# Diagonal blocks of a causal attention streamed only as far as the mask needs, with one head's row blocks mirrored over the column tiles

### What does this kernel compute?

```python
A1 = jnp.where(causal, jnp.einsum('bhnd,bhmd->bhnm', Q1, K1) * scaling, -jnp.inf)
A2 = jnp.where(causal, jnp.einsum('bhnd,bhmd->bhnm', Q2, K2) * scaling, -jnp.inf)
attn = jax.nn.softmax(A1, axis=-1) - lam * jax.nn.softmax(A2, axis=-1)
O = jnp.einsum('bhnm,bhmd->bhnd', attn, V)
```

### What does the change do?

In a diagonal block the column tile that holds row block b of 32 rows needs only 32(b+1) of the 128 columns. The matmuls of the maximum pass now end there, and those of the scores start there. The tiles are thereby unequally long, so the two maps of the second head are laid in reverse over the column tiles (row block 3 on tile 0, and so on), maps are taken in the order 0, 2, 1, 3, and within a unit the tile that is free first by a running count is issued first. A semaphore is now raised by each tile's last matmul, and consumers wait for four. The reversed head needs a mirrored causal mask for VectorE, a mirrored identity for turning the maxima, value rows projected in mirrored order, and on GpSimd a multiply of the bf16 pairs with a mirrored 0/1 mask in place of half of the select. PSUM left unwritten by a score matmul must hold old scores; where it last held output sums, the whole block is written.

```diff
+MAP_ORDER = (0, 2, 1, 3)
+def taken(c0, c1):
+    if c1 - c0 == MAPS:
+        return slice(0, MAPS), [(c, c) for c in MAP_ORDER]
+    if c1 - c0 == 2:
+        return slice(c0 // 2, MAPS, 2), [(c0 // 2 + 2 * k, k) for k in range(2)]
+    return slice(MAP_ORDER[c0], MAP_ORDER[c0] + 1), [(MAP_ORDER[c0], 0)]
+def mirrored(c):
+    return c // 2 == 1
...
# plan(), the model that fixes the order
-            now += w / 2.4 + matmul
+            now += (w - (48 * (what[3] - what[2]) if holds_diagonal(what) else 0)) / 2.4 + matmul
...
-            now += w / 2.4 + matmul
+            now += (w - (48 * (what[2] - what[1]) if masked(j) else 0)) / 2.4 + matmul
...
-                    pool = max(pool, act + 250) + 650
+                    pool = max(pool, act + 250) + 1000
...
# GpSimd, mask
-                    nc.gpsimd.affine_select(out=probs[slot][:, :, 0:P], in_=probs[slot][:, :, 0:P], compare_op=ALU.is_ge,
-                                            fill=0.0, base=0, pattern=[[0, MAPS], [1, P]],
-                                            channel_multiplier=-1).then_inc(s_mask, 1)
+                    nc.gpsimd.affine_select(out=probs[slot][:, 0:2, 0:P], in_=probs[slot][:, 0:2, 0:P], compare_op=ALU.is_ge,
+                                            fill=0.0, base=0, pattern=[[0, 2], [1, P]], channel_multiplier=-1)
...
+                    nc.gpsimd.tensor_tensor(out=probs[slot][:, 2:4, 0:P].bitcast(I32), in0=probs[slot][:, 2:4, 0:P].bitcast(I32),
+                                            in1=keep.unsqueeze(1).broadcast_to([P, 2, P]), op=ALU.mult).then_inc(s_mask, 1)
...
# VectorE, maxima
-                    for c in range(c0, c1):
-                        here = slice((c - c0) * w, (c - c0 + 1) * w)
+                    for c, k in places:
+                        here = slice(k * w, (k + 1) * w)
...
-                                                              in1=causal[:, BANK - w:BANK], scale=1.0, scalar=-3.0e38,
...
+                                                              in1=(causal2 if mirrored(c) else causal)[:, BANK - w:BANK], scale=1.0,
...
# TensorE, value projection
-                    nc.tensor.matmul(dst[:, 0:2 * DH * H], xT[:, t * P:(t + 1) * P], wv[:, :],
-                                     start=True, stop=True).then_inc(s_vproj, 1)
+                    heads_of = wv[:, :].rearrange("p (g h d) -> p g h d", g=GB, h=2)
+                    for h in range(2):
+                        for j in range(COLS):
+                            b = t * P + 32 * (COLS - 1 - j if h else j)
+                            at = dst[32 * j:32 * (j + 1), h * DH * H:(h + 1) * DH * H].rearrange("p (g d) -> p g d", g=GB)
+                            last = nc.tensor.matmul(at, xT[:, b:b + 32], heads_of[:, :, h, :], start=True, stop=True)
+                    last.then_inc(s_vproj, 1)
...
# TensorE, the passes
+            lanes = [0] * COLS
+            sums_in = [[[False] * BANK for j in range(COLS)] for k in range(NRING_B)]
+            def in_turn(columns):
+                at = 0
+                for j in sorted(range(COLS), key=lambda j: (lanes[j], columns[j])):
+                    at = max(at, lanes[j])
+                    lanes[j] = at + columns[j]
+                    yield j
...
# maximum pass
-                for c in range(c0, c1):
-                    at = (c - c0) * (z - a)
-                    for j in range(COLS):
-                        last = nc.tensor.matmul(ring_a[idx % NRING][32 * j:32 * (j + 1), at:at + z - a],
-                                                operand(q_op, first_q, g, ROWS, c, i * P + 32 * j, i * P + 32 * (j + 1)),
-                                                operand(k_op, first_k, g, ROWS, c, a, z), start=True, stop=True)
-                last.then_inc(s_afill, 1)
+                places = taken(c0, c1)[1]
+                for c, k in places:
+                    rows = [COLS - 1 - j if mirrored(c) else j for j in range(COLS)]
+                    cols = [z - a - (P - 32 * (b + 1) if holds_diagonal(unit) else 0) for b in rows]
+                    for j in in_turn(cols):
+                        q0, at = i * P + 32 * rows[j], k * (z - a)
+                        last = nc.tensor.matmul(ring_a[idx % NRING][32 * j:32 * (j + 1), at:at + cols[j]],
+                                                operand(q_op, first_q, g, ROWS, c, q0, q0 + 32),
+                                                operand(k_op, first_k, g, ROWS, c, a, a + cols[j]), start=True, stop=True)
+                        if (c, k) == places[-1]:
+                            last.then_inc(s_afill, 1)
...
# scores (likewise, from the other end)
+                    skip = [32 * b if a == P * s else 0 for b in rows]
+                    skip = [0 if any(sums_in[idx % NRING_B][j][at:at + skip[j]]) else skip[j] for j in range(COLS)]
+                    for j in in_turn([z - a - x for x in skip]):
...
# products with the values
-                for c in range(MAPS):
+                for c in in_turn([4 * (z - a)] * COLS):
```

More of the change, by code:

```diff
@@ L393, in build @@
 def build(nc, X, XT, WqT, WkT, WvT, WoT, lq1, lk1, lq2, lk2, rms, Wg, W1, W2, c_ident, c_causal, c_same, c_before,
-          c_weight, c_step, out):
+          c_weight, c_step, c_causal2, c_ident2, c_keep, out):
     parts_dram = nc.dram_tensor("parts", (2, 3, G * MAPS * DH, N), BF16).ap()
@@ L417, in build @@
         causal = sb("causal", [P, BANK])
+        causal2 = sb("causal2", [P, BANK])
+        identb2 = sb("identb2", [P, P], BF16)
         same = sb("same", [P, P])
@@ L470, in build, with m_part @@
         m_neg = sb("m_neg", [P, MAPS * NT])
-        m_parts = sb("m_parts", [P, 2, MAPS * NT], BF16)
+        m_parts = sb("m_parts", [P, 2, 3 * MAPS * NT], BF16)
+        m_half = MAPS * NT // 2
+        def m_part(r):
+            return m_parts[:, r, :].rearrange("p (h z) -> p h z", z=3 * m_half)[:, :, 0:m_half]
         mT = sb("mT", [2 * MAPS * NT, P], BF16)
@@ L492, in build @@
         cmp2 = sb("cmp2", [P, P])
+        keep = cmp[:, 2, :].bitcast(I32)
         scan = sb("scan", [P, P])
@@ L527, in build @@
         s_masks = sem("s_masks")
+        s_causal2 = sem("s_causal2")
+        s_mirror = sem("s_mirror")
         s_lam = sem("s_lam")
@@ L674, in _ @@
                 sp.dma_start(*first_k_rows(1, r)).then_inc(s_half[1], 16)
+            sp.dma_start(identb2[:, :].bitcast(I32), c_ident2).then_inc(s_mirror, 16)
+            sp.dma_start(keep, c_keep).then_inc(s_mirror, 16)
             for m, v in enumerate((lq1, lk1, lq2, lk2)):
@@ L776, in add_maps @@
                                         in1=o_two[:, :, :, :], op=ALU.add).then_inc(s_ochain, 1)
+            first_mask = True
             for kind, g, what in POOL_ORDER:
@@ L781, in _ @@
                     waited(s_bfree, B_THROUGH[g, what])
-                    nc.gpsimd.affine_select(out=probs[slot][:, :, 0:P], in_=probs[slot][:, :, 0:P], compare_op=ALU.is_ge,
-                                            fill=0.0, base=0, pattern=[[0, MAPS], [1, P]],
-                                            channel_multiplier=-1).then_inc(s_mask, 1)
+                    nc.gpsimd.affine_select(out=probs[slot][:, 0:2, 0:P], in_=probs[slot][:, 0:2, 0:P], compare_op=ALU.is_ge,
+                                            fill=0.0, base=0, pattern=[[0, 2], [1, P]], channel_multiplier=-1)
+                    if first_mask:
+                        pool.wait_ge(s_mirror, 32)
+                        first_mask = False
+                    nc.gpsimd.tensor_tensor(out=probs[slot][:, 2:4, 0:P].bitcast(I32), in0=probs[slot][:, 2:4, 0:P].bitcast(I32),
+                                            in1=keep.unsqueeze(1).broadcast_to([P, 2, P]), op=ALU.mult).then_inc(s_mask, 1)
                 elif kind == "values":
@@ L793, in _ @@
             nc.scalar.dma_start(wk[:, :], WkT).then_inc(s_wk, 16)
+            nc.scalar.dma_start(causal2[:, BANK - P:BANK], c_causal2).then_inc(s_causal2, 16)
             def early(k):
@@ L823, in copy_values @@
                 nc.scalar.activation(v_all[:, b * GB:(b + 1) * GB, :, i, :],
-                                     proj_bank(N_QK + t)[:, 0:2 * DH * H].rearrange("p (g h d) -> p g h d", g=GB, h=2),
+                                     proj_bank(N_QK + t)[:, 0:2 * DH * H].rearrange("p (h g d) -> p g h d", g=GB, h=2),
                                      ACT.Copy).then_inc(s_vcopy, 1)
@@ L851, in out_transposed @@
                     act.wait_ge(s_ouse, g)
-                act.wait_ge(s_bfill, idx + 1)
+                act.wait_ge(s_bfill, COLS * (idx + 1))
                 nc.scalar.activation(o_tr[:, 4 * half:4 * half + 4, :, :].rearrange("p t c d -> p (t c d)"), ring_b[idx % NRING_B][:, :],
@@ L867, in score @@
                         act.wait_ge(s_stored[SLOT_STORES[tile]], 16 * len(STORED[SLOT_STORES[tile]]))
-                act.wait_ge(s_bfill, idx + 1)
-                nc.scalar.activation(probs[tile % NSLOT][:, c0:c1, 0:z - a],
```

(68 more changed lines are left out.)

### Where does the old version spend its time?

One profiled execution on the slowest core, in us unless ns is written; L12 is line 12 of the kernel. 1 busy time (PEld: TensorE's weight loads), 2 busy tenths in 40 slices (PEclk: granted clock), 3 DMA queues, 4 the chain that ended last, 5 costly groups with the idle time before them and its releaser, 6 DMA issues.

```text
span 593.6 us, 22842 instructions
## 1 busy us (share of the span) xinstructions
PE 577.2 (97%) x9541; PEld 352.0 (59%) x9541; DVE 513.4 (86%) x1855; ACT 411.8 (69%) x816; POOL 157.6 (27%) x245
## 2 busy tenths in 40 slices
PE   9999999999999999999999999999899999999995
PEld 5333656565665556656556565656465464369994
DVE  4899999999999999999999999999968534779997
ACT  4864877978879788787978879788875757650000
POOL 4882041141431414323152231514413100000000
PEclk9999999999999999999999999999998999999998
DMA  5686720220202202021120211200000000000010
GB/s 155 182 272 199 221 84 20 67 70 17 83 13 74 63 24 84 4 83 50 38 83 5 83 38 49 83 4 4 3 2 3 0 1 0 2 0 2 19 37 19
DMA packets 18551, 33.24 MB, mean 56 GB/s; under 512 B 3712, under 2 KB 14592, under 8 KB 16288
## 3 DMA queue, kind: packets, MB, share of 16 engines
q1 hardware_dynamic: 18304, 31.65, 17.5%
q10 hardware_dynamic: 144, 0.13, 0.1%
HBM read 24.17 MB, written 7.34 MB: 53 GB/s over the span
## 4 chain that ended last, share of the span: by engine, by line
PE 78%; DVE 14%; DMA 3%; ACT 2%; issue 2%; POOL 0%; SPq 0%; DVEq 0%; ACTq 0%; POOLq 0%
PE bank L1302 20%; PE bank L1280 19%; PE bank L1329 19%; PE bank L1416 8%; DVE o_all L1207 6%; PE bank L1312 3%; PE bank L1232 3%; DMA arena<-mT 2%; DVE m_raw L971 2%; ACT arena L869 2%; DVE rest L967 1%; PE bank L1355 1%; PE bank L1432 1%; DVE o_all L1077 1%; DVE stats L1068 1%
## 5 line engine op out<-in xcount | busy, mean ns | idle before, releaser
L869 ACT ACTIVATE arena<-bank 128x512 f32<-128x512 f32 (+1 forms) x608 | 305.7, 588 | 64.5 <-PE bank L1302 62.8
L1280 PE MATMUL bank<-arena 72*32 72x512 bf16 (+3 forms) x3072 | 225.9, 326 | 0.0
L1302 PE MATMUL bank<-arena 74*32 74x512 bf16 (+3 forms) x3072 | 221.3, 327 | 2.6 <-DMA arena<-mT 1.2
L967 DVE CUSTOM_DVE_ANT_0 rest<-bank,causal 128x512 bf16<-128x512 f32 (+3 forms) x512 | 217.1, 482 | 4.2 <-PE bank L1280 3.4
L971 DVE TENSOR_REDUCE m_raw<-bank 128x1 f32<-128x512 f32 x256 | 164.6, 679 | 19.5 <-PE bank L1280 19.0
L1329 PE MATMUL bank<-arena 128*32 128x256 f32 (+2 forms) x2304 | 179.4, 381 | 1.6 <-POOL arena L782 1.3
L782 POOL TENSOR_SCALAR_AFFINE_SELECT arena<-arena 128x512 f32<-128x512 f32 x128 | 82.2, 648 | 285.0 <-ACT arena L869 284.7
L1302 PEld LDWEIGHTS bank<-arena 74*32 74x32 bf16 x3072 | 82.7, 95 | 67.4 <-ACT arena L869 23.8
L1280 PEld LDWEIGHTS bank<-arena 72*32 72x32 bf16 x3072 | 82.3, 96 | 58.4 <-issue 12.4
L1329 PEld LDWEIGHTS bank<-arena 128*32 128x32 f32 x2304 | 75.9, 110 | 37.8 <-issue 5.2
L1432 PE MATMUL bank<-w,arena 128*128 128x128 f32 x512 | 58.0, 276 | 1.8 <-DVE o_all L1207 1.8
(11 more groups left out here) (142 smaller groups left out, 354.2 us busy)
## 6 DMA issues: line engine op xcount, KB each, us to landing
arena<-parts SPq DMA_DIRECT2D x90, 192.0 KB
parts<-arena SPq DMA_DIRECT2D x12, 384.0 KB, 6.2
arena<-first SPq DMA_DIRECT2D x12, 96.0 KB
parts<-arena SPq DMA_DIRECT2D x4, 288.0 KB, 4.5
w<-in_W SPq DMA_DIRECT2D x1, 1024.0 KB, 5.8
out<-o_all SPq DMA_DIRECT2D x3, 256.0 KB, 2.3
xT<-in_XT SPq DMA_DIRECT2D x2, 256.0 KB, 4.0
xT<-in_XT SPq DMA_DIRECT2D x1, 512.0 KB, 3.6
```

The lines of the kernel that those rows point to most:

```text
L869: nc.scalar.activation(probs[tile % NSLOT][:, c0:c1, 0:z - a], ring_b[idx % NRING_B][:, 0:(c1 - c0) * (z - a)].rearrange("p (c n) -> p c n ...
L967: last = nc.vector.tensor_tensor_reduce(out=summed[:, slot, here], in0=src[:, here], in1=causal[:, BANK - w:BANK], scale=1.0, scalar=-3.0e ...
L1280: last = nc.tensor.matmul(ring_a[idx % NRING][32 * j:32 * (j + 1), at:at + z - a], operand(q_op, first_q, g, ROWS, c, i * P + 32 * j, i * ...
L1302: last = nc.tensor.matmul(ring_b[idx % NRING_B][32 * j:32 * (j + 1), at:at + z - a], operand(k_op, first_k, g, SROWS, c, s * P + 32 * j, s ...
```

### How fast was the old version?

| quantity | value |
|---|---|
| time, median of 3 runs | 592.6 us (592.5 to 594.36) |
| the profiled execution's time | 595.32 us |
| span of the profile | 593.6 us |
| TensorE matmul busy | 577.2 us, 97% |
| VectorE busy | 513.4 us, 86% |
| ScalarE busy | 411.8 us, 69% |
| GpSimd busy | 157.6 us, 27% |
| share of TensorE in the chain that ended last | 78% |
| granted TensorE clock, mean | 0.993 of full speed |

### What happened to the run time?

The edit cost 1.2% of the run time.

The changed kernel takes 601.5 us (median of 4 runs, 600.73 to 602.42) against 593.48 us for the kernel before (4 runs): it became slower by 8 us. The ratio on record is 1.0119, 95% interval 1.0085 to 1.0153; the two medians alone give 1.0135. Ratios, and the time given for the old order, leave out executions that ran long at a lower granted clock. The span of the profiled execution grew from 593.6 to 600.0 us.

A forecast was written before the change was run, and what follows sets the result against it. TensorE was taken to bound the sixteen groups, VectorE just behind and limiting after the change. 592.6 - 10.2 (14 groups) - 0.7 (last group) + 0.5 (loads, memset) = 582.2 us, range 577 to 591.

The forecast's parts named there:

- GpSimd has room, and the products follow their scores with a lag: Mask as two GpSimd operations, about 1.1 us; GpSimd busy 17.71 of 60 us, so the sum holds no term for it.
- The saving on TensorE: Diagonal blocks of the max pass and scores: fewer columns save 1.32 us per group, leaving TensorE 23.66 us.
- TensorE is busy for all 60 us: Stretches at 60 and 240 us before the change: read as TensorE bounding the kernel through the sixteen groups.
- VectorE as the next limit: Each group: VectorE still reads full blocks, 23.86 us, so it becomes the limit with only 1.12 us of idle time to win.
- The start: Added work at the beginning: early loads and a memset cost about 0.5 us.
- The feared way to slower: Unequal tiles: staggered starts cost some 20 ns in each of about 110 units, 2.2 us a group, making 607 us; slower 0.12.
- The gain itself: Group period falls 0.73 us to near 24.25 us: 10.2 us over 14 groups, about 0.7 us in the last.

The follow-up runs named there:

- the old order: Changed kernel, its order-fixing model given the old column counts and mask time: 600.8 us, ratio 1.0090; with the single select too, 597.26 us, ratio 1.0067.

### Why was the prediction wrong?

The prediction was 582.2 us, 10.4 us below the kernel before; measured were 601.5 us, 8 us above it.

**The main cause is the longer mask on GpSimd.** The reversed head needs its own mask, so one select of 634 ns became a select and a multiply of 406 + 733 ns. With the old single select put back, and all else of the change kept, the kernel took 593.63 us: 7.9 us less, level with the kernel before. (That kernel masks the mirrored head in the wrong rows: it prices the mask and is no way out.) A group fell from 25.00 to 24.56 us by that, and the last two groups from 52.7 to 49.2 us, of which 2.2 us are two stretches at half clock that only the profile with the long mask had.

**The step that failed** was "GpSimd has room, and the products follow their scores with a lag". The mask's length was forecast well (about 1.1 us, measured 1.14), but its cost was put at nothing: it was weighed by GpSimd's busy share (17.71 of 60 us), while a mask is a link in a chain of waits, and there its length counts. The lag was read from the order of the kernel before, and the change alters the order too: its model, told that matmuls are shorter, puts a group's first product right behind the second tile's scores, where the old one put it behind those of the first four tiles. TensorE works in the order given, so it now stands at that product until four exponentials (2.07 us), the select and the multiply are done. The mask and the order cost together: in the steady groups, with the old order a long or a short mask made no difference (24.82 and 24.81 us a group), with the new order it made 0.44 us. In the last two groups, where the maxima run out, the long mask cost 3.1 us with the old order, and 1.2 us with the new one where profiles without half clock are compared.

**The saving on TensorE** was forecast as 1.32 us a group. It is there, a little smaller: the columns of all matmuls in a group, over four tiles at 2.4 GHz (an f32 product of 256 columns counted as the 0.43 us that it takes, the output transposes as their 1.02 us), come to 24.09 us before and 22.96 us after, 1.13 us less. Where a score bank last held output sums the whole block is written, which keeps some columns. But a group took 24.97 us before and 25.00 us after, so all of it became waiting: for the mask, and for banks that ScalarE still read (33.8 us in 260 us, against 10.5 before). "TensorE is busy for all 60 us" misled as well: after the change it is busy 59.15 us of 60, with columns for 92% of the time. The Trainium skill, in "Trainium Kernel Development and Optimization", Performance Expectations, calls matmul busy time a bad metric for how close a kernel is to roofline, because matmuls are pipelined; the two numbers of this trace agree.

**VectorE as the next limit**, at 23.86 us a group, was wrong, and with it the 0.73 us a group that were forecast as two thirds of its idle 1.12 us (two thirds are 0.75). With 9 to 10 us of its 57 us in each 60 us taken away, by leaving 128 columns of each wide block out of the maxima, a group stayed at 25.00 us in the changed kernel and at 24.96 us in the kernel before; and with the single select as well it stayed at 24.56 us. So VectorE's idle time was not what limits the gain.

**The start** was put at 0.5 us for loads and a memset. Up to the third group it cost 2.7 us, by a way that the prediction did not have. TensorE had less to do before the first scores: the maxima's diagonal blocks became shorter, and so did the value projection, split into small matmuls (0.44 us a step in place of 0.63, 16 steps). The transfer that the first scores need came no sooner (they start at 51.94 us, before at 52.00), so TensorE waited 3.05 us for it in place of 0.71, and its granted clock fell to 1.2 GHz from 51.4 to 61.6 us. With 12 rounds of filler matmuls in that wait the kernel took 597.96 us, 3.5 us less (the intervals overlap); in its profile 1.3 us of that lie at the start, where the half clock shrank to 6.8 us, and 2.2 us in the last two groups, in two shorter half-clock stretches that only the changed kernel's own profile had there and whose cause is not shown. With the single select and the filler together the clock stayed at 2.4 GHz through the start, the first group's output transposes came at 78.4 us (before 78.2, after the change 82.6), and the time was 590.24 us, ratio 0.9949 (0.9920 to 0.9978) to the kernel before.

**The feared way to slower**, tiles of unequal length that do not run on by themselves, did not come. A diagonal score unit (one map's block, four matmuls) whose tiles stream 512, 480, 448 and 416 columns takes 0.19 to 0.20 us, what 464 columns take, and not the 0.22 us of the longest. The Trainium skill, in "TensorEngine Tiling (Array Packing)", Key Properties, says that tiles operate independently; these rows agree.

**The gain itself** was put too high as well: without both costs the kernel still took 590.24 us, 8 us above the forecast, and a group won 0.41 us (24.97 to 24.56), not 0.73. What holds it at 24.56 us is open. VectorE does not. The first product's weights are still loaded only 0.15 us after the single select has ended, behind 0.39 us of idle time (0.83 with the long mask), and TensorE's waits for ScalarE's banks, 34.1 us in 260 us, are the largest that are left. No run took either away.

### What carries over to other kernels?

An engine with much idle time can still be the one that costs: ask of every operation that a change lengthens who waits for its end, and how soon after its start. Where one engine's work is put in a fixed order by a model, a change of the model's numbers is a change of its own, and the waits read from the old order do not hold for the new. And shortening the work of the bounding engine in a stretch where it must wait anyway can cost its clock, as it did here.

### What did the runs show of the hardware?

Not expected was what a lighter TensorE does to its own clock. In the kernel after, the granted clock fell from 2.4 to 1.2 GHz at 51.4 us; in the 15 us before that TensorE was busy 10.0 us, and since 48.9 us it stood in a wait that lasted 3.05 us. The clock stayed there until 61.6 us although TensorE was busy for all 5 us from 55 to 60 us. The kernel before, busy 14.0 us in the same 15 us, kept 2.4 GHz. With the filler in the wait TensorE was busy 12.3 us of them with the long mask and 12.4 us with the single select; in the first the clock fell at 54.2 us, in the second it did not, and what made the difference is not shown.
